# Output groups of a graph transformer layer run inside the steps that drain the last batch of edges

### What does this kernel compute?

```python
h = jnp.maximum(_layernorm(x), 0.0)
q = (h @ Wq + bq).reshape(n, H, C); k = (h @ Wk + bk).reshape(n, H, C); v = (h @ Wv + bv).reshape(n, H, C)
e = (edge_attr @ We).reshape(-1, H, C)
alpha = jnp.einsum('ehc,ehc->eh', q[dst], k[src] + e) / np.sqrt(C)
amax = jax.ops.segment_max(alpha, dst, num_segments=n)
ex = jnp.exp(alpha - amax[dst])
denom = jax.ops.segment_sum(ex, dst, num_segments=n)
agg = jax.ops.segment_sum((v[src] + e) * (ex / (denom[dst] + 1e-16))[:, :, None], dst, num_segments=n)
out = agg.reshape(n, 128) + (h @ Wskip + bskip)
g = gelu(gelu(out @ W1 + b1) @ W2 + b2)
return x + out + g
```

### Which lines change?

The stage `output` goes, and its work moves into `edges`. Each engine gets a `tick(k)`, which does one part of its work for several output groups; each of the 13 draining steps runs two ticks, and the ticks that are left follow. A group is final by a bound known ahead (`final_items`), because the items are sorted. Skip and x rows of nine groups are fetched into the SBUF of the queries as soon as the last queries have been read, and other buffers of the edge stage are used again. The sums of the drain use the same two PSUM banks as the steps ahead of it, where they used four in turns, as `p_e` and `p_qd` now hold output layers. The reciprocals of the denominators are taken in six parts. The output code is no longer a loop.

```diff
+WID = 4
+NOUT = -(-NB // WID)
+FETCH = 9
+RESB = 8
+OB = 4
+GONE = 4
...
-            return isinstance(turn, int) and turn == TURNS and s >= 0
-
-        def sum_bank(turn, s, i):
-
-            banks = (p_e, p_qd) if draining(turn, s) and s % 2 == 1 else p_ag
...
+        def final_items(g):
+
+            return NI if g == NOUT - 1 else NT - 1 + g * WID + width(g)
...
+        x_buf = [rows4(late_rows, 2 * k) for k in range(FETCH)]
+        skip_buf = [rows4(late_rows, 2 * k + 1) for k in range(FETCH)]
+        res = [rows4(late_rows, 2 * FETCH + k) if k < RESB // 2 else rows4(early_rows, k) for k in range(RESB)]
+        o = [rows4(early_rows, k) for k in range(OB)]
...
+            sp.wait_ge(q_ps, NG)
+            for g in range(FETCH):
+                move(g, skip_buf[g], skip_dram, loaded[g], True)
+                move(g, x_buf[g], x, loaded[g], True)
...
+                    sp.dma_start(w2s, w2).then_inc(mlp_in, 16)
+            for g in range(NOUT + GONE):
+                if g + FETCH < NOUT:
+                    k = g % FETCH
+                    sp.wait_ge(out_ready, g + 1)
+                    move(g + FETCH, skip_buf[k], skip_dram, loaded[k], True)
+                    sp.wait_ge(xo_ready, g + 1)
+                    move(g + FETCH, x_buf[k], x, loaded[k], True)
+                if g >= GONE:
+                    sp.wait_ge(res_ready, g - GONE + 1)
...
+            pool.wait_ge(alpha_done, NG)
+            for g in range(NOUT):
+                w = width(g)
+                pool.wait_ge(out_ready, g + 1)
+                pool.wait_ge(loaded[g % FETCH], fetched(g))
+                if g >= RESB:
+                    pool.wait_ge(out_stored[g % RESB], stored(g - RESB))
+                nc.gpsimd.tensor_tensor(res[g % RESB][:, 0:w, :], o[g % OB][:, 0:w, :], x_buf[g % FETCH][:, 0:w, :], ALU.add
+                                        ).then_inc(xo_ready, 1)
+
         @block.vector
         def _(dve):
...
+            def normalise(g):
+
+                w, k = width(g), g % OB
+                if not w:
+                    return
+                rows = acc[:, g * WID:g * WID + w, :].rearrange("p u (h c) -> p u h c", c=CW)
+                if g == 0:
+                    dve.wait_ge(alpha_done, NG)
+                dve.wait_ge(den_inv, dens[1])
+                dve.wait_ge(acc_done, final_items(g))
+                wait(dve, ot_ps, g - OB + 1)
+                wait(dve, xo_ready, g - OB + 1)
+                V.tensor_tensor(o[k][:, 0:w, :].rearrange("p u (h c) -> p u h c", h=H), rows[:, :, :, 0:C],
+                                den[:, g * WID:g * WID + w, :].unsqueeze(3).broadcast_to([P, w, H, C]), ALU.mult).then_inc(normed, 1)
+
+            def skipped(g):
+
+                w, k = width(g), g % OB
+                if not w:
+                    return
+                dve.wait_ge(normed, g + 1)
+                dve.wait_ge(loaded[g % FETCH], fetched(g))
+                V.tensor_tensor(o[k][:, 0:w, :], o[k][:, 0:w, :], skip_buf[g % FETCH][:, 0:w, :], ALU.add).then_inc(out_ready, 1)
+
+            def finish(g):
+
+                w = width(g)
+                if not w:
+                    return
+                dve.wait_ge(y_ps, g + 1)
+                dve.wait_ge(xo_ready, g + 1)
+                rows = res[g % RESB][:, 0:w, :].rearrange("p u d -> p (u d)")
+                V.tensor_tensor(rows, rows, p_3[:, 0:w * D], ALU.add).then_inc(res_ready, 1)
+
+            def tick(k):
+                normalise(k)
+                finish(k - GONE)
+                skipped(k)
+
             def draining_step(turn, s):
 
                 blocks = blocks_of(EngineType.DVE, UNR * turn + s - LAG - 1)
-                weigh(turn, s)
+                first = s != GB // 2
+                if first:
+                    weigh(turn, s)
                 if starts_batch(s):
                     rescale(turn, s, blocks)
-                for i in range(GI):
-                    add_item(turn, s, i, blocks)
-                    if i < 3:
-                        softmax(turn, s, i)
+                add_item(turn, s, 0, blocks)
+                softmax(turn, s, 0)
+                add_item(turn, s, 1, blocks)
+                last = s == STEPS_LEFT - 1
+                if last:
+                    add_item(turn, s, 2, blocks)
+                    add_item(turn, s, 3, blocks)
+                reciprocals(min(NOUT, OUT_FROM + s) if s in (0, 6, 9, 10, 11, 12) else 0)
+                tick(2 * s)
+                softmax(turn, s, 1)
+                if not last:
+                    add_item(turn, s, 2, blocks)
+                    add_item(turn, s, 3, blocks)
+                if not first:
+                    weigh(turn, s)
+                softmax(turn, s, 2)
+                tick(2 * s + 1)
 
             def step(turn, s):
                 n = UNR * turn + s
@@ -883,7 +1026,9 @@
                     step(turn, s)
             for s in range(STEPS_LEFT):
 
-                (step if s == GB // 2 else draining_step)(TURNS, s)
...
+            def transposed(g):
+                m = width(g) * P
+                if m:
+                    act.wait_ge(ot_ps, g + 1)
+                    if g == 0:
+                        act.wait_ge(q_ps, NG)
+                    wait(act, h1_ps, g)
+                    S.activation(ot[:, 0:m], p_o[:, 0:m], ACT.Copy).then_inc(ot_sb, 1)
+
+            def layer(g, ps, h, source, bias, done, taken):
+                m = width(g) * P
+                if m:
+                    act.wait_ge(ps, g + 1)
+                    wait(act, taken, g)
+                    S.activation(h[:, 0:m], source[:, 0:m], ACT.Gelu_apprx_tanh, bias=bias[:, 0:1]).then_inc(done, 1)
+
+            def tick(k):
+                if k == 0:
+                    act.wait_ge(mlp_in, 64)
+                    act.wait_ge(e_ps, NG)
+                transposed(k)
+                layer(k - 1, h1_ps, h1, p_1, b1s, h1_sb, h2_ps)
+                layer(k - 2, h2_ps, h2, p_2, b2s, h2_sb, y_ps)
+
+            def step(turn, s, ticks=()):
                 j, jj = behind(turn, s)
                 if s % GB == 4 and j is not None:
                     act.wait_ge(diff_done, j + 1)
...
                     S.activation(zf[:, :, 1:CW], row, ACT.Copy).then_inc(z_f, 1)
                 one_hots(turn, s + 2)
+                for k in ticks:
+                    tick(k)
                 if s % GB == 4 and j is not None:
                     act.wait_ge(f_ps, j + 1)
...
+                step(TURNS, s, (2 * s, 2 * s + 1))
+            for k in range(2 * STEPS_LEFT, NOUT + GONE):
+                tick(k)
...
-
-                        if s + LAG >= 2:
-                            pe.wait_ge(acc_done, GI * (n - 2) + i + 2)
...
+            def rows_in(g):
+                if width(g):
+                    pe.wait_ge(out_ready, g + 1)
+                    if g == 0:
+                        pe.wait_ge(at_sb, NG)
+                    wait(pe, ot_sb, g)
+                    for u in range(width(g)):
+                        last = T.transpose(p_o[:, u * P:(u + 1) * P], o[g % OB][:, u, :], ident[:])
...
+            def first_layer(g):
+                m = width(g) * P
+                if m:
+                    if g == 0:
+                        pe.wait_ge(mlp_in, 64)
+                        pe.wait_ge(st_sb, NG)
+                    pe.wait_ge(ot_sb, g + 1)
+                    wait(pe, h1_sb, g)
+                    T.matmul(p_1[:, 0:m], w1s, ot[:, 0:m], start=True, stop=True).then_inc(h1_ps, 1)
...
+                m = width(g) * P
+                if m:
+                    if g == 0:
+                        pe.wait_ge(v_done, NG)
+                    pe.wait_ge(h1_sb, g + 1)
...
+            def rows_out(g):
+                if width(g):
+                    if g == 0:
+                        pe.wait_ge(prod_done, NG)
+                    pe.wait_ge(h2_sb, g + 1)
+                    wait(pe, res_ready, g)
+                    for u in range(width(g)):
+                        last = T.transpose(p_3[:, u * P:(u + 1) * P], h2[:, u * P:(u + 1) * P], ident[:])
+                    last.then_inc(y_ps, 1)
+
+            def tick(k):
+                first_layer(k - 1)
+                second_layer(k - 2)
+                rows_out(k - 3)
+                rows_in(k)
+
+            def draining_step(turn, s):
+                softmax(turn, s, 0)
+                tick(2 * s)
+                softmax(turn, s, 1)
+                sums(turn, s - LAG)
+                tick(2 * s + 1)
                 softmax(turn, s, 2)
...
-def output(nc, x, w1, b1, w2, b2, out, dram, acc, ident):
...
```

More of the change, by code:

```diff
@@ L539, in _, with edges @@
                 pair(PAIRS - 1)
-def edges(nc, attr, we, dram, qt, acc, ident, brow):
+def edges(nc, x, attr, we, w1, b1, w2, b2, out, dram, qt, acc, ident, brow):
     kv_dram, skip_dram, dst_dram, src_dram, tag_dram, pen_dram, cp_dram, erec_dram, brow_dram, tail_dram = dram
@@ L547, in edges @@
     STEPS_LEFT = LAG + 1
+    OUT_FROM = 13
```

(205 more changed lines are left out.)

### Where does the old version spend its time?

How to read it: one execution, slowest core, us unless ns; L and a number is a source line. 1 busy time by engine, 2 the same in 40 slices (tenths; PEclk the granted TensorE clock), 3 DMA queues, 4 the chain that set the end, 5 groups by cost and what they waited for, 6 DMA issues and landing times. The chain is left out here.

```text
span 2405.1 us, 59954 instructions
## 1 busy us (share of the span) xinstructions
PE 1883.3 (78%) x11541; PEld 1311.3 (55%) x11542; DVE 1896.5 (79%) x4847; ACT 1641.6 (68%) x5236; POOL 1708.3 (71%) x1755
## 2 busy tenths in 40 slices
PE   6777777877787778777777888787878777877869
PEld 2334555655565555555555555565556555555544
DVE  7767877887787878778877887788878787877866
ACT  4455776776677677767666776677667667776736
POOL 5327777777777777777777777777777777777714
PEclk9898999999999999999999999999999999999979
DMA  8866444444444444444444444444444444444428
GB/s 238 236 176 183 123 117 121 118 120 119 121 118 120 118 121 117 119 118 119 119 119 122 119 121 118 121 119 119 117 122 118 118 119 121 119 117 119 111 79 244
DMA packets 425639, 312.84 MB, mean 130 GB/s; under 512 B 280975, under 2 KB 370556, under 8 KB 425078
## 3 DMA queue, kind: packets, MB, share of 16 engines
q0 software_dynamic: 81984, 225.10, 32.8%
q1 hardware_dynamic: 343350, 85.12, 16.0%
HBM read 279.20 MB, written 34.48 MB: 130 GB/s over the span
## 5 line engine op out<-in xcount | busy, mean ns | idle before, releaser
L713 POOL DMA_INDIRECT kvr<-kv_rows,erec x1664 | 1614.4, 970 | 507.8 <-issue 494.7
L1009 PE MATMUL p_e<-we,at 128*128 128x512 f32 x832 | 483.3, 664 | 416.5 <-DVE val L844 413.2
L839 DVE TENSOR_TENSOR kvr<-kvr,p_e 128x512 f32<-128x512 f32 x416 | 283.9, 683 | 381.2 <-DMA kvr<-kv_rows,erec 248.1
L1020 PEld LDWEIGHTS p_qd<-qt,st 128*128 128x128 f32 x3328 | 428.7, 200 | 244.0 <-issue 243.3
L904 ACT ACTIVATE onehot<-iota_f,erec 128x128 f32<-128x128 f32 x1664 | 526.4, 389 | 8.6 <-DMA erec<-item_edges 8.6
L1020 PE MATMUL p_qd<-qt,st 128*128 x3328 | 489.1, 292 | 0.0
L1043 PE MATMUL p_ag<-wv,onehot 128*128 128x132 f32 x3280 | 462.7, 283 | 26.1 <-DVE acc L741 16.3
L741 DVE TENSOR_TENSOR acc<-acc,p_ag 128x132 f32 x1640 | 457.6, 279 | 32.2 <-PE p_ag L1043 22.3
L1043 PEld LDWEIGHTS p_ag<-wv,onehot 128*128 128x128 f32 x3280 | 416.3, 195 | 38.5 <-DVE acc L741 26.4
L933 ACT ACTIVATE wv<-val,ex 128x33 f32<-128x33 f32 x1664 | 394.7, 313 | 8.9 <-issue 8.9
L1009 PEld LDWEIGHTS p_e<-we,at 128*128 128x128 f32 x832 | 128.5, 194 | 497.0 <-issue 403.1
(11 more groups left out here) (147 smaller groups left out, 1297.4 us busy)
## 6 DMA issues: line engine op xcount, KB each, us to landing
kvr<-kv_rows,erec POOLq DMA_INDIRECT x1664
araw<-in_edge_attr_dram SPq DMA_DIRECT2D x1536, 16.0 KB
kv_rows<-nodes SPq DMA_DIRECT2D x13, 896.0 KB, 4.4
skip<-skip_rows SPq DMA_DIRECT2D x24, 256.0 KB, 3.4
x<-in_x_dram SPq DMA_DIRECT2D x24, 256.0 KB, 3.7
out_dram<-res SPq DMA_DIRECT2D x24, 256.0 KB, 2.7
skip_rows<-nodes SPq DMA_DIRECT2D x13, 448.0 KB, 5.7
xs<-in_x_dram SPq DMA_DIRECT2D x29, 128.0 KB, 3.4
```

Source lines behind the costliest of these rows:

```text
L713: nc.gpsimd.indirect_dma_start(out=kvr[:, s % SLOTS, i, :], out_offset=None, in_=kv_dram, in_offset=bass.IndirectOffsetOnAxis(ap=erec[:, j ...
L839: V.tensor_tensor(kpart, kpart, pe_, ALU.add).then_inc(k_done, 1)
L1009: T.matmul(p_e[:], at[:], we4[:].rearrange("a i c -> a (i c)"), start=True, stop=True).then_inc(e_ps, 1)
L1020: last = T.matmul(p_qd[:, i * P:(i + 1) * P], st[:, i, :], qt[:, bass.ds(blocks[i], 1), :].rearrange("p a d -> p (a d)"), start=True, stop ...
```

### How fast was the old version?

| | before |
|---|---|
| median of three runs | 2391.97 us |
| lowest and highest run | 2388.87 and 2400.85 us |
| span of the profiled execution | 2405.1 us (its own time, an execution apart from the three runs) |
| TensorE busy | 1883.3 us (78%) |
| VectorE busy | 1896.5 us (79%) |
| ScalarE busy | 1641.6 us (68%) |
| GpSimd busy | 1708.3 us (71%) |
| mean granted TensorE clock | 0.957 |

### What did the forecast say?

TensorE's waits for ScalarE's copy and gelu were to bound each tick at 4.3 us: first rows 5, 24 ticks 101, table loads 4 and tail 8 make 118 us against 116, so 2394 us, range 2374 to 2414.

### Faster or slower?

Slower: a run takes 0.68% more time than it did.

| | before | after |
|---|---|---|
| median of seven runs each | 2396.23 us | 2408.57 us |
| ratio of the times, 95% interval | | 1.0068, 1.0053 to 1.0082 |
| span of the profiled execution | 2405.1 us | 2406.6 us |
| end of the last products to the end of the span | 116.1 us | 131.6 us |

The change makes the kernel slower, by 0.68%, some 16 us. From the last reduction of products on (2289.05 and 2275.03 us) the changed kernel takes 15.5 us more, which fits the measured loss.

A forecast was written before the change was run, and what follows sets the result against it.

The forecast's parts named there:

- the mechanism that the prediction named: Output ticks: TensorE waits 1.55 us per group for ScalarE's copy and gelu; a tick takes 4.3 us, not 2.75.
- the term for the first 24 ticks with their table loads: After the first rows go in: 24 ticks make 101 us, three or four gelu/exp table loads add 4 us.
- The slower way that it named: Granted clock stays low under TensorE's waits: 2.75 us of work becomes 5.5; a third of groups so gives 2417 us.
- within 0.5%: Whole kernel: the changed time stays within 0.5% of the time before, chance 0.43.
- The first rows: Start of the output ticks: the first rows go into TensorE about 5 us after 2289 us.
- the tail: End of the kernel, after the 24 ticks: 8 us.
- The expectation for the order of before in the changed kernel: ScalarE's tick, gelu before copy: TensorE's wait falls from 1.43 to 0.95 us, 8 us in all, ratio 1.002 to 1.005.

### Why the prediction missed the direction, and what makes the change slower

The prediction was 2394 us, no change, with 0.43 for that and 0.29 for slower; 2408.57 us lies in its range (2374 to 2414), and the direction was missed. It is the width of the range that covers the time: for the stretch from the last products to the end the sum was 118 us, and 131.6 came.

**The main cause of the loss is ScalarE's order in a tick, the mechanism that the prediction named.** It said that ScalarE's tick copies the transposed rows of group k before the first gelu of group k-1, so that TensorE waits for both, and that a group would take 4.3 us and not 2.75. The trace after shows 4.18 us where the clock is full. That order alone, put into the kernel before, costs 1.54%, from 2392.37 to 2428.99 us. With the order of before put back into the changed kernel (two lines swapped), the change goes from 0.68% slower to 0.31% faster, 2386.91 us. The overlap itself works: with the same ticks put behind the drain the kernel takes 2435.11 us, so running them in the drain saves some 26 us, of which some 5 come from a drain that is longer there than in the kernel before (41 us for 36). The change loses since all the rest of it gains only some 7 us on the kernel before (the 0.31%), and the order costs 22 to 24.

**The step that failed is the term for the first 24 ticks with their table loads**: 101 + 4 us forecast, 116.0 measured. Of the 11 us, nearly all lies in two places. The four ticks around the step in which the softmax takes its exponentials (ticks 7 to 11) took 28.8 us, where four usual ones take 16.7. Each of the four loads there (1.28 us) stands where TensorE waits for ScalarE, the third by way of VectorE. Behind the first three the granted clock fell to half (a layer took 1.71 us for 0.86, four transposes 1.02 us for 0.44); behind the fourth a layer took 0.86 us, as at full clock. With relu in place of both gelus, so that no table is loaded, these ticks took 19.0 us; so loads and slow clock cost 9.8 us, 5.1 of it the loads themselves. The 4.7 left is put down to the clock, which is an estimate: the rows of the chain of waits that ran below full clock are 4.2 us longer in all than usual. The clock fell in these ticks only with both causes together: it was 1.00 with all the loads and ScalarE's order of before, and 1.00 with the order of the change and no loads.

The other place is ticks 0 to 3, which ran at a mean clock of 0.68 and took 16.1 us. A fifth load, for the first gelu, lies there (three or four were forecast in all), and TensorE waits for it; with relu for the gelus these ticks took 12.2 us.

The Trainium skill's page "ScalarE: Activation LUTs" (What ACT_TABLE_LOAD costs) puts a load at about 1283 ns and a switch with its drain at about 2.66 us. The trace agrees on the load, but here it began 0.02 us after the gelu ahead of it had ended and the exponential began 0.01 us after it (2315.95 to 2317.24 us), so the switch cost the load alone.

**The slower way that it named came true in part.** It gave 2417 us if a third of the groups ran at half clock. About three did in the trace (layers from 2288.54, 2318.98 and 2325.00 us), not eight, and with the loads that was enough to leave "within 0.5%". The loads were counted by their length alone, as if TensorE's clock did not depend on the waits that they make.

**The other terms.** The first rows went in 5.7 us after the last products (5 forecast), and the tail took 9.9 us (8 forecast). The early fetch of skip and x rows, which the prediction passed over, costs little: from the end of the last gather's issue to the first operation on what it fetched went 4.8 us, 4.2 before.

**The expectation for the order of before in the changed kernel was wrong in size too**: 8 us were expected from the shorter wait, 24 came by the traces. The usual ticks (3 to 7 and 11 to 24) gave 10.4 us; 12.9 came from ticks 0 to 3 and 7 to 11, where the clock fell less or not at all.

### What carries over to other kernels?

When a loop over stages is cut into ticks, the order within each in-order engine's tick is part of the critical loop: put first what has long been ready (here the gelu of the group before), then what must wait for this tick. Price a wait of TensorE not by its length alone but also by the clock that it may cost afterwards (here an estimated 4.7 us beside 5.1 us of loads). Interleaving two stages whose ScalarE functions need different tables puts loads on the loop that were outside it: the changed kernel has five loads behind the last products, and one with the ticks behind the drain.

### What did the runs show of the hardware?

VectorE's normalising multiply, both inputs in SBUF, took 0.68 us when it started ahead of GpSimd's add, and 1.1 to 1.3 us when that add was running: it ended 0.55 us after the add did. Timeline of after, and of the kernel with the ticks behind the drain:

```profile
2360.66 1.26 POOL L793 TENSOR_TENSOR qt<-kvr,qt 128x512 f32<-128x512 f32 x1 [2.65 <-DVE kvr L927]
...
2361.13 1.34 DVE L917 TENSOR_TENSOR kvr<-acc,qt 128x512 f32<-128x512 f32 x1
```

```profile
2374.10 0.69 DVE L917 TENSOR_TENSOR kvr<-acc,qt 128x512 f32<-128x512 f32 x1
...
2374.26 1.65 POOL L793 TENSOR_TENSOR qt<-kvr,qt 128x512 f32<-128x512 f32 x1 [2.54 <-DVE kvr L927]
```

Which of the two comes first decides who is longer: the add took 1.26 us in the first pair of rows and 1.65 us in the second. The Trainium skill's page "SBUF — State Buffer" (SBUF: two separate sides) tells of a port pair of the two engines that is locked for a whole instruction by the one that starts first; these rows agree. The wait cost no time in ticks 11 to 24, as what TensorE waited for there was ScalarE.
